# Order of one attention step: context projections between the score pairs, first probability transposes behind the fourth pair

**Profile.** How to read it: one execution, slowest core, us unless ns; L and a number is a source line. 1 busy time by engine, 2 the same in 40 slices (tenths; PEclk the granted TensorE clock), 3 DMA queues, 4 the chain that set the end, 5 groups by cost and what they waited for, 6 DMA issues and landing times.

```text
span 682.9 us, 13257 instructions
## 1 busy us (share of the span) xinstructions
PE 650.6 (95%) x4404; PEld 551.6 (81%) x4404; DVE 513.5 (75%) x1350; ACT 370.1 (54%) x676; POOL 258.9 (38%) x277
## 2 busy tenths in 40 slices
PE   1699999999999999999999999989999999999997
PEld 0468778788797797887987978878989989999996
DVE  4666887889788888887887888676798975574554
ACT  3367664645655656556456565454655445444442
POOL 2654947545447356455464564403110110110100
PEclk9989999999999999999999999999999999999999
DMA  8200000000000000000000000000000001000001
GB/s 316 88 1 28 1 28 27 1 27 16 11 27 0 27 27 0 27 27 0 27 0 27 0 0 0 1 1 1 1 1 1 0 31 63 32 6 25 31 19 43
DMA packets 15656, 16.90 MB, mean 25 GB/s; under 512 B 784, under 2 KB 14608, under 8 KB 15632
## 3 DMA queue, kind: packets, MB, share of 16 engines
q1 hardware_dynamic: 15344, 15.99, 7.0%
q10 hardware_dynamic: 288, 0.60, 0.3%
HBM read 12.40 MB, written 4.19 MB: 24 GB/s over the span
## 4 chain that ended last, share of the span: by engine, by line
PE 87%; issue 2%; DVE 2%; POOL 2%; ACT 1%; DVEq 0%; POOLq 0%; ACTq 0%
PE bank L264 22%; PE bank L363 15%; PE bank L486 15%; PE bank L470 14%; PE bank L351 7%; PE bank L311 2%; PE bank L310 2%; PE bank L330 2%; PE bank L309 1%; PE bank L378 1%; PE bank L459 1%; PE bank L312 1%; PE bank L313 1%; PE bank L320 1%; POOL w_lo L1239 1%
## 5 line engine op out<-in xcount | busy, mean ns | idle before, releaser
L363 PE MATMUL bank<-v_aug,probT 128*128 128x65 f32 x1024 | 127.4, 270 | 1.1 <-DVE probT L635 0.5
L363 PEld LDWEIGHTS bank<-v_aug,probT 128*128 128x128 f32 x1024 | 124.3, 191 | 3.5 <-issue 1.0
L1023 ACT ACTIVATE prob<-prob,mn 128x512 f32<-128x512 f32 x128 | 85.5, 715 | 41.2 <-DVE mn L628 41.2
L628 DVE CUSTOM_DVE_ANT_0 prob<-bank,maskb 128x512 f32<-128x512 f32 x128 | 83.2, 687 | 29.5 <-PE bank L264 28.3
L1113 ACT ACTIVATE prob<-bank,vecs_sb 128x512 f32<-128x512 f32 x72 | 49.5, 688 | 86.7 <-PE bank L470 86.2
L786 DVE TENSOR_TENSOR h_lo<-prob,h_hi 128x512 fp32r<-128x512 f32 x72 | 56.7, 789 | 48.6 <-ACT h_hi L1118 47.3
L1030 ACT COPY probT<-bank 128x512 f32<-128x512 f32 x64 | 37.3, 583 | 86.1 <-PE bank L351 86.1
L486 PE MATMUL bank<-w_hi,h_hi 128*128 128x256 f32 x288 | 82.1, 285 | 0.5 <-ACT h_hi L1118 0.5
L486 PE MATMUL bank<-w_lo,h_hi 128*128 128x256 f32 x288 | 80.4, 279 | 0.0
L486 PE MATMUL bank<-w_hi,h_lo 128*128 128x256 f32 x288 | 80.3, 279 | 0.0
L351 PE MATMUL bank<-vecs_sb,prob 128*128 128x128 f32 x512 | 79.3, 276 | 0.0
(11 more groups left out here) (162 smaller groups left out, 1526.6 us busy)
## 6 DMA issues: line engine op xcount, KB each, us to landing
x_all<-in_x SPq DMA_DIRECT2D x16, 256.0 KB, 2.6
out<-x_all SPq DMA_DIRECT2D x7, 512.0 KB, 2.9
c_in<-in_ctx_in SPq DMA_DIRECT2D x16, 192.0 KB, 2.9
x_all<-in_w SPq DMA_DIRECT2D x2, 1152.0 KB, 12.4
sq<-in_w_lat SPq DMA_DIRECT2D x1, 768.0 KB, 7.6
row_b<-in_rows ACTq DMA_DIRECT2D x1, 512.0 KB, 6.0
prob<-in_w_ctx SPq DMA_DIRECT2D x1, 512.0 KB, 8.3
mask_all<-in_mask SPq DMA_DIRECT2D x1, 512.0 KB, 9.3
```

Of the source, the lines that this page charges most:

```text
L363: last = pe.matmul(o_bank[:, h * (DH + 1):(h + 1) * (DH + 1)], probT[:, u % 4, k, :], v_aug[p][:, k, h, :], start=(k == 0), stop=(k == KT ...
L628: dve.tensor_tensor_reduce(prob[:, u, :], s_bank[u % 2][:, :], maskb[p][:, :], 1.0, BIG, ALU.add, ALU.min, mn[:, u:u + 1]).then_inc(s_mask ...
L1023: act.activation(prob[:, u, :], prob[:, u, :], ACT.Exp, bias=mn[:, u:u + 1], scale=-1.0).then_inc(p_ready, 1)
```

**Timings so far.**

| what | value |
|---|---|
| time, median of 3 (lowest to highest) | 688.98 us (688.73 to 690.29) |
| span of the profiled execution | 682.9 us |
| TensorE busy | 650.6 us (95%) |
| VectorE busy | 513.5 us (75%) |
| ScalarE busy | 370.1 us (54%) |
| GpSimd busy | 258.9 us (38%) |
| one step, 203.8 to 230.9 us: TensorE, VectorE, ScalarE busy | 27.03, 22.75, 15.70 us of 27.10 |
| granted TensorE clock in that step | 1.00 |

**Reference program.**

```python
xn = layernorm(x, ln_x_g, ln_x_b)
ln = layernorm(latents, ln_l_g, ln_l_b)
q = ln @ Wq.T
kv = jnp.concatenate([xn @ Wkv.T, ln @ Wlkv.T], axis=1)
k, v = (kv[..., :INNER], kv[..., INNER:])
...
qn = rmsnorm(q, qn_g) * SCALE
kn = rmsnorm(k, kn_g)
attn = jnp.einsum('bhid,bhjd->bhij', qn, kn)
...
attn = jax.nn.softmax(attn, axis=-1)
out = jnp.einsum('bhij,bhjd->bhid', attn, v)
out = out.transpose(0, 2, 1, 3).reshape(b, m, INNER)
return out @ Wo.T + bo
```

**Modification.** On TensorE, context projection 0 comes between the second and third score pairs and context projection 1 between the third and fourth; the transposes of units 0 and 1 come behind the fourth pair, and the projection of the latent values comes ahead of the first weighted values, where it stood ahead of the fifth. On VectorE, the copy of transposed unit 0 comes behind the mask operation of unit 7, and the square sums of the latent part come ahead of that of unit 4. On ScalarE, the copies out of the context projections come ahead of the exponentials of units 4 to 7. No operation is added or removed.

```diff
@@ TensorE, step @@
                 scores(t, 2)
+                project_ctx(f, (0,))
+                scores(t, 4)
+                project_ctx(f, (1,))
+                scores(t, 6)
                 prob_transposes(t, 0)
-                scores(t, 4)
-                project_ctx(f, (0,))
-                scores(t, 6)
                 prob_transposes(t, 1)
-                project_ctx(f, (1,))
+                project_v(f, ("kT0", t + 1))
                 weighted_values(t, 0, p)
                 attend(t, p, range(2, 5))
                 prob_transposes(t, 5)
-                project_v(f, ("kT0", t + 1))
                 weighted_values(t, 4, p)
@@ VectorE, step @@
                 mask_and_min(t, range(2, 4), p)
+                square_sums_lat(f)
+                mask_and_min(t, range(4, 8), p)
                 probT_even(t, 0)
-                mask_and_min(t, range(4, 6), p)
-                square_sums_lat(f)
-                mask_and_min(t, (6, 7), p)
                 if more:
                     moments(n, p, th)
@@ ScalarE, step @@
                 exponentials(t, (2, 3))
+                kv_out(f, 1 - p)
                 exponentials(t, (4, 5, 6, 7))
                 for u in (1, 3, 5, 7):
                     probT_odd(t, u)
-                    if u == 1:
-                        kv_out(f, 1 - p)
```

**Effect.** The kernel now needs 0.85% more time.

The changed kernel takes 693.05 us (median of 9 runs, 692.62 to 695.24) where the kernel before takes 688.73 us (684.22 to 690.62): ratio 1.0085, 95% interval 1.0055 to 1.0114, so it is slower. Executions of the kernel before lie at two levels, near 684.5 us and near 690 us (in a later series at a mean granted TensorE clock of 0.993 to 0.997 and of 0.984 to 0.985; the changed kernel's stand at 0.991 to 0.996), and the traced one (span 682.9 us) belongs to the lower, which is why the two traces differ by more than the medians do.

A forecast was written before the change was run, and what follows sets the result against it. The prediction took VectorE's serial list from the last score pair on to bound the step, despite TensorE's busy 27.1 us. A delay of 0.45 us over 15 steps, about 6.5 us, gave 695.5 us, range 686 to 701.

The forecast's parts named there:

- The third score pair overlaps once its banks are free: On TensorE, the third score pair with a projection in between should overlap, worth some 0.6 us a step.
- The last pair ends after two projections and two overlapped pairs in a row: On TensorE, the last score pair would end 5.32 us behind 207.52, at 212.84 instead of 212.41.
- VectorE's list behind the last mask: VectorE's serial work up to the copy of unit 6, lengthened by unit 0's copy (about 0.6 us), ending near 224.75 us.
- The sum: End of VectorE's copy of unit 6: 224.21 + 0.43 + 0.61 - 0.50 = 224.75 us.
- The projection as lost filler in front of the fifth weighted values: On TensorE, moving the value projection removes filler where the out bank must first be read; no separate size given.
- The size: Weighted values of unit 6 start about 0.45 us later each step; over 15 steps about 6.5 us.
- The other side: VectorE keeps up and the overlapped pair's 0.6 us comes through in most steps: about 682 us; chance of faster 0.2.

**Why the prediction was right, and where its reason was not.**

The main cause of the slowdown: in the new order the fourth weighted values of a step end 0.8 us later (16.13 us into the step in place of 15.30), and everything behind them follows at a fixed distance. In seven kernels whose step went from 27.05 to 28.42 us, the step was always the end of the fourth weighted values plus 11.72 to 11.77 us. Behind that end VectorE does the reciprocal, the normalised output, the normalisation for the element after next, the copy of the values and the copy of unit 6 without a gap, and in the changed kernel TensorE's weighted values of unit 6 wait for it, 5.16 us behind that end, and all later work with them. With the whole value projection still behind the fourth weighted values, as in the kernel before, TensorE's own work up to there takes as long without a wait (5.27 us), so the distance hardly depends on where the projection stands.

Why they end later: the last score pair ends 0.4 us later because both context projections stand ahead of it, and the first weighted values start 2.35 us behind it, 0.3 us more than before. The last 0.1 us come in the four weighted values themselves (4.78 us in place of 4.69). Two things fill these 2.35 us side by side. TensorE does two sets of transposes and the value projection, and VectorE does two masks and then the copy of unit 0, which earlier was made long before. With half of the value projection moved away, TensorE waited 0.61 us for that copy and the step stayed at 27.85 us; with the copy given to ScalarE alone the step was 27.73 us; with both the step was 27.05 us and the kernel took 682.3 us, 11 us less than the changed kernel.

Point by point:

- Forecast slower, at 695.5 us in a range of 686 to 701: measured 693.05 us. Direction and range held.
- The third score pair overlaps once its banks are free: right, it took 0.90 us where 0.91 was forecast. The Trainium skill, "TensorEngine Tiling (Array Packing)", section "Gotcha 1: PSUM Pressure", says that row tiles write to different PSUM banks and cannot use one at once; this trace agrees as far as it goes, the two 64-row products that the kernel sends to two banks running together in 0.50 us (241.32); that one bank would not do for both, no run here shows.
- The last pair ends after two projections and two overlapped pairs in a row, at 9.01 us into the step: right, 9.00.
- VectorE's list behind the last mask, longer by the copy of unit 0, ends later and sets the step, "although TensorE arrives earlier": this step failed. TensorE arrives later, not earlier, at the work that VectorE needs. The prediction counted the value projection only as lost filler (work that fills a wait) in front of the fifth weighted values and not as 1.5 us of work set ahead of the first four. Moving it alone in the kernel before made the step 1.35 us longer. And the list was not full: with the copy of unit 0 taken off it, VectorE waited 0.54 us more and the step gained 0.12 us. The sum let all 0.50 us of this list's idle time vanish; 0.30 us stayed in the changed kernel, both pieces waits for TensorE. The copy of unit 0 did matter, but as something that the first weighted values wait for.
- The projection as lost filler in front of the fifth weighted values: it is there, a wait of 0.29 us for the normalised output, but off the path. With half of the projection put back there the wait was gone and the step did not change.
- The size: 0.45 us a step was forecast, 0.79 measured. The count of steps was too large in turn: eleven middle steps lose 0.7 to 1.1 us each, the first two together 0.2 and the last two nothing, so the loop lost 9.1 us in the traces, not 15 times 0.79. That the forecast of 695.5 us comes so near is partly luck: a step's loss was put too small and the number of steps too large, and the medians differ by only 4.3 us because the executions of the kernel before spread from 684.2 to 690.6 us.
- The other side, that collisions in the normalisation might fall elsewhere and let VectorE keep up: the collision moved to another operation and cost the same. Beside GpSimd's scaling of the context keys one operation took 1.17 us in place of 0.40 before, and another 1.03 in place of 0.30 after.

**What to carry to other kernels.**

An engine that a profile shows busy almost without a wait (27.03 of 27.10 us here) need not be what a change has to relieve: the third pair's 0.6 us won on TensorE shortened no middle step, not even with both edits (27.05 us). Find the piece of work after which the rest of the period has a fixed length, and judge every move by whether it brings that piece earlier or later. Filler that was free behind that piece costs nearly its whole duration ahead of it. When two engines fill the same gap side by side, undoing either alone shows next to nothing (0.1 and 0.0 us a step here, 0.8 us together); try both together before calling a cause refuted.

**What the runs showed of the hardware.**

TensorE's clock fell to its lower level after short waits, and not in every execution. The stretches of the changed kernel with half of the projection back, behind its loop; the columns are the length, the busy time of PE (matmuls), PEld (weight loads), DVE (VectorE), ACT (ScalarE) and POOL (GpSimd) with the number of instructions, then the granted clock, the DMA share and GB/s:

```profile
458.00:464.00 6.00, 5.68 (x22) 3.87 (x24) 3.90 (x11) 3.83 (x6) 0.00 (x0) 0.73 0.00 1
464.00:470.00 6.00, 6.00 (x29) 5.26 (x28) 3.26 (x10) 2.09 (x4) 0.00 (x0) 0.50 0.01 3
470.00:476.00 6.00, 5.86 (x35) 5.62 (x33) 1.90 (x7) 1.86 (x4) 0.00 (x0) 0.63 0.00 0
```

The granted clock is 0.50 (1.2 GHz in place of 2.4) from 464 to 470 us, after TensorE had waited 0.62, 0.24, 1.01 and 0.20 us between 453 and 461 us. From the transposes of the last looped step to those of the last element took 29.78 us there; in the changed kernel itself 24.15 us, so the fall cost about 5.6 us. Where the value projection alone was moved ahead, the clock fell at the same place (0.50 from 470 to 476 us), for 5.5 us. The repeat of the changed kernel had the same waits (0.61, 0.24, 1.02 and 0.19 us) at the same place and kept its clock at 1.00 from 450 to 474 us.

The changed kernel with the whole projection back, which waits 1.1 to 1.6 us in every step, lost its clock within the loop: 0.50 from 137 to 143 us, after a wait of 1.56 us that ended at 134.80.

```profile
131.00:137.00 6.00, 4.44 (x30) 3.57 (x29) 3.53 (x15) 3.95 (x8) 2.10 (x3) 0.88 0.01 3
137.00:143.00 6.00, 6.00 (x31) 6.00 (x31) 3.11 (x4) 0.58 (x1) 4.78 (x5) 0.50 0.00 0
```

A second fall follows, with a mean clock of 0.91 from 161 to 181 us. The two cost some 6.5 us together: these two steps take 33.05 and 29.43 us, and 28.16 and 27.80 us in the changed kernel, although the order of work loses nothing in a usual step. Whether the wait brought the fall is not shown: waits of 1.2 and 1.3 us in the later steps left the clock at 1.00.

The collision named above, in the changed kernel: GpSimd's multiplication and the VectorE operation that began during it.

```profile
253.34 1.07 POOL L1195 TENSOR_TENSOR kc<-kc,rr 128x512 f32<-128x512 f32 x1
```
```profile
253.43 1.03 DVE L584 TENSOR_SCALAR cn<-c_in,mv,rstd 128x64 f32<-128x64 f32 x1
```

The same operation took 0.30 us at 254.99, without GpSimd beside it. The Trainium skill, "SBUF — State Buffer", section "SBUF: two separate sides", says that VectorE and GpSimd share a port pair that one instruction holds to its end while the other is blocked, where the VectorE operation runs in a two-port mode or reads two inputs from SBUF; the trace agrees, the slowed operation ending 0.05 us behind GpSimd's, but it does not show the mode.
